# Delta attention and the FP4 feed-forward of a two-layer block as one program per engine

### What does this kernel compute?

```python
def step(carry, inp):                      # L1 attention, H=16 heads of DH=64, T=1024 tokens
    S, R = carry
    q_t, k_t, v_t, a_t, aR_t, b_t, g_t = inp
    kn = k_t / max(norm(k_t), 1e-12)
    pred = einsum('bhji,bhj->bhi', S, kn)
    r = clip(v_t - pred, -1, 1)
    S = a_t[..., None] * S
    S = S + b_t * kn[..., None] * (v_t - einsum('bhd,bhde->bhe', kn, S))[..., None, :]
    o = einsum('bhji,bhj->bhi', S, q_t)
    R = aR_t[..., None] * R
    R = R + g_t * kn[..., None] * (r - einsum('bhd,bhde->bhe', kn, R))[..., None, :]
    return (S, R), o + einsum('bhji,bhj->bhi', R, q_t)
...
def fp4(x):                                # blocks of 16 along the last axis
    scale = max(max(abs(block)) / 6, 1e-12)
    return nearest(GRID, abs(x / scale)) * sign(x) * scale
x = x + L1_attn(layernorm(x))
z = fp4(layernorm(x))                      # 4096 tokens x 256
h = silu(z @ fp4(w_gate).T) * (z @ fp4(w_up).T)     # 704 wide
out = x + fp4(h) @ fp4(w_down).T
```

### What was edited?

`chunked_delta` becomes `delta_and_feed_forward`: each engine has one program for both, without the barrier, and the feed-forward has no tiles of its own for anything large. Its weights and x lie where the delta attention's projection weights lay, and its other tiles and PSUM banks are views of the delta attention's. In the last chunk the state updates (the spread copies of U, their products and the adds onto the state M) and the transposed keys that only they use are left out. Norm and rounding of the first trip's z stand in the last period. Trips 0, 2, 4, 6 come first, which read tokens of the first half of each batch row (chunks 0 to 15), then trips 1, 3, 5, 7. In a tile the gate and up products, the silu and the product h are taken in two halves with other work between them; transposes, down product and output of a tile come two tiles behind the gate product, the rounding's second half one tile behind. GpSimd keeps only the small per-row scales. ScalarE normalises z, makes the rounding step with a Relu and copies out the result; VectorE does both rounding passes of z; the residual is added by a product with the identity.

```diff
-def chunked_delta(nc, consts):
+def delta_and_feed_forward(nc, consts, out, T, I):
...
+        LAST = NCH - 1
+        ORDER = [t for late in range(2) for t in range(late, TRIPS, 2)]
+        LATE = S // 2 // C
+        early, _ = consts["early"]
+        packed = early[:, 0:FFW]; xs = early[:, ends[0]:ends[1]].rearrange("p (b u d) -> p b u d", b=XB, u=UN)
...
+        ps_z, ps_h, ps_y = un[:, 1], [Bp[:, 0:512], Bp[:, 512:1024]], un[:, 0]
+        ps_g, ps_u = [A[:, 0:512], A[:, 512:1024]], [Cp[:], un[:, 2]]
... SyncE
-            need(sp_, added, 16 * B * NCH)
+            def load_trip(t):
+                wait_added(sp_, LATE if ORDER[t] % 2 == 0 else NCH)
+                sp_.dma_start(xs[:, t % XB], trip_rows(x_out, t)).then_inc(xs_loaded[t % XB], 16)
+
+            sp_.wait_ge(v_psum, 2 * NCH)
+            load_trip(0)
+            load_trip(1)
+            sp_.dma_start(packed, consts["ff_weights"]).then_inc(w_loaded, 16)
... GpSimd
+            def scales(t):
+                pool.wait_ge(fvar_ready, t + 1)
+                if t > 0:
+                    pool.wait_ge(zs_ready, t * UN)
+                pc.link(nc.gpsimd.tensor_tensor(frstd[:], fve[:], mhalf[:].to_broadcast([P, UN]), ALU.pow))
+                pc.link(nc.gpsimd.tensor_tensor(fnb[:], fmv[:, :, 0], frstd[:], ALU.mult))
+                nc.gpsimd.tensor_tensor(fnb[:], fnb[:], neg[:], ALU.mult).then_inc(nb_ready, 1)
... VectorE, in the period
+                carry = state and i < LAST
-                if state:
+                if carry:
                     update(i, 1, 0)
...
+                if i == LAST:
+                    trip_norm(0)          # later in the period: z_exponents(0), z_levels(0)
... VectorE, feed-forward
+            def z_levels(t):
+                dve.wait_ge(zabove_ready, t + 1)
+                c.link(nc.vector.scalar_tensor_tensor(zlevel, zabove, HALF_STEP, zratio, ALU.add, ALU.add))
+                c.link(nc.vector.scalar_tensor_tensor(zlevel, zlevel, HALF_STEP, zabove, ALU.subtract, ALU.subtract))
+                if t > 0:
+                    dve.wait_ge(zT_psum, t * 2)
+                nc.vector.tensor_tensor(in_blocks(flat(qz, "u d")), in_blocks(zlevel), per_block(zscl[:], NZ), ALU.mult).then_inc(qz_ready, 1)
...
+            for n in range(NT):
+                t, u = divmod(n, UN)
+                hidden(n, 0)
+                if n >= 1:
+                    levels(n - 1)
+                hidden(n, 1)
+                exponents(n)
+                if t + 1 < TRIPS:
+                    if u == 0:
+                        trip_norm(t + 1)
+                    elif u == 1:
+                        z_exponents(t + 1)
+                    elif u == 2:
+                        z_levels(t + 1)
+            levels(NT - 1)
... ScalarE
                 nc.scalar.copy(U[:, rec], wu[:, :, 2 + rec]).then_inc(u_ready, 1)
+                if i == LAST:
+                    return
...
+            def steps_above(n):
+                act.wait_ge(expo_ready, n + 1)
+                if n >= 2:
+                    act.wait_ge(qh_ready, n - 1)
+                nc.scalar.activation(above[:, n % 2], expo[:, n % 2], ACT.Relu, bias=below[:], scale=HALF_STEP).then_inc(above_ready, 1)
...
+            for n in range(NT):
+                t, u = divmod(n, UN)
+                more = t + 1 < TRIPS
+                silus(n, 0)
+                if n == 0:
+                    turned_outputs(LAST, 3)
+                if n >= 2:
+                    copy_hT(n - 2)
+                if u == 2 and more:
+                    z_above(t + 1)
+                silus(n, 1)
+                if n == 0:
+                    result(LAST)
+                if u == 1 and more:
+                    normalised(t + 1)
+                if u == 3 and more:
+                    copy_zT(t + 1, 0)
+                if n >= 2:
+                    tile_out(n - 2)
+                if u == 3 and more:
+                    copy_zT(t + 1, 1)
+                steps_above(n)
... TensorE
+            def down(n):
+                pe.wait_ge(hT_ready, n + 1)
+                need(pe, y_ready, n)
+                mm(ps_y[:, 0:D], ident[:], xs[:, (n // UN) % XB, n % UN, :], start=True, stop=False)
+                for k in range(IC):
+                    width = min(P, I - k * P)
+                    ins = mm(ps_y[:, 0:D], hqT[0:width, n % 2, k, :], downT[0:width, k, :], start=False, stop=(k == IC - 1))
+                ins.then_inc(y_psum, 1)
...
+                if i == LAST:
+                    transpose_z(0, 0)     # likewise transpose_z(0, 1), after inner_outputs(i, par, 3, 0)
...
+            for n in range(NT):
+                t, u = divmod(n, UN)
+                turn = u == 3 and t + 1 < TRIPS
+                gate_up(n, 0)
+                if n == 0:
+                    turned_outputs(LAST, 3)
+                if n >= 2:
+                    transpose_h(n - 2)
+                gate_up(n, 1)
+                if n == 0:
+                    for part in range(4):
+                        result(LAST, part)
+                if turn:
+                    transpose_z(t + 1, 0)
+                if n >= 2:
+                    down(n - 2)
+                if turn:
+                    transpose_z(t + 1, 1)
+            for n in (NT - 2, NT - 1):
+                transpose_h(n)
+                down(n)
```

More of the change, by code:

```diff
@@ L985, in chunked_delta @@
         LOADS, READY = 7, 6
+        LAST = NCH - 1
+        IC = -(-I // P)
+        HI = I // 2
+        NT = T // P
+        UN = 4
+        TRIPS = NT // UN
+        XB = 3
+        FFW = 2 * KD * I + IC * D
+        NZ, NB = UN * D // FP4_BLOCK, I // FP4_BLOCK
+        ORDER = [t for late in range(2) for t in range(late, TRIPS, 2)]
+        LATE = S // 2 // C
+        flat = lambda a, axes: a.rearrange(f"p {axes} -> p ({axes})")
+        early, _ = consts["early"]
+        ends = [FFW, FFW + XB * UN * D, FFW + (XB + 1) * UN * D, FFW + (XB + 2) * UN * D]
@@ new lines, in delta_and_feed_forward @@
+        zlevel = eGn[:, 0, 0:UN * D]
+        zqT = [a.rearrange("p (u k t) -> p u k t", u=UN, k=KD) for a in (flat(QT[:], "h t"), eG[:, 0, 0:UN * D])]
+        states, grams, factors_, factors_r = flat(M[:], "r h b e"), flat(gm[:], "a g q c"), flat(FSh[:], "a h k t"), flat(FRh[:], "a h k t")
+        two = lambda a: a.rearrange("p (k f) -> p k f", k=2)
+        h, qh = two(states[:, 0:2 * I]), two(states[:, 2 * I:4 * I])
+        silu, ratio, expo = (two(grams[:, 2 * i * I:2 * (i + 1) * I]) for i in range(3)); level = grams[:, 6 * I:7 * I]
@@ new lines, in delta_and_feed_forward @@
+        above = two(factors_[:, 0:2 * I]); hqT = factors_[:, 2 * I:2 * I + 2 * IC * P].rearrange("p (n k t) -> p n k t", n=2, k=IC)
+        ys = factors_r[:, 0:UN * D].rearrange("p (u d) -> p u d", u=UN)
+        fst = m.sb("fst", [P, UN, 6]); fmv = m.sb("fmv", [P, UN, 2]); fve = m.sb("fve", [P, UN]); frstd = m.sb("frstd", [P, UN]); fnb = m.sb("fnb", [P, UN])
+        neg = m.sb("neg", [P, UN]); below = m.sb("below", [P, 1]); hscl = m.sb("hscl", [P, 2, NB]); zscl = m.sb("zscl", [P, NZ]); amax = m.sb("amax", [P, NZ]); inv = m.sb("inv", [P, NZ])
@@ new lines, in delta_and_feed_forward @@
+        gu_psum = m.sem("gu_psum"); silu_ready = m.sem("silu_ready"); h_ready = m.sem("h_ready"); expo_ready = m.sem("expo_ready"); above_ready = m.sem("above_ready"); qh_ready = m.sem("qh_ready")
+        hT_psum = m.sem("hT_psum"); hT_ready = m.sem("hT_ready"); y_psum = m.sem("y_psum"); y_ready = m.sem("y_ready"); stored = [m.sem(f"stored{i}") for i in range(UN)]
+        added_late = m.sem("added_late")
+        trip_rows = lambda a, t: a[ORDER[t] * (UN * P):(ORDER[t] + 1) * (UN * P), :].rearrange("(u p) d -> p u d", p=P)
@@ L1040, in _ @@
             every_period(period)
-            need(sp_, added, 16 * B * NCH)
+            def load_trip(t):
[5 more added lines that the diff above has]
+            sp_.dma_start(packed, consts["ff_weights"]).then_inc(w_loaded, 16)
+            for t in range(TRIPS):
+                if t + 2 < TRIPS:
+                    if t > 0:
+                        sp_.wait_ge(y_ready, t * UN)
+                    load_trip(t + 2)
+                for u in range(UN):
+                    sp_.wait_ge(y_ready, t * UN + u + 1)
+                    sp_.dma_start(tile_rows(out, t, u), ys[:, u, :]).then_inc(stored[u], 16)
+            for u in range(UN):
+                sp_.wait_ge(stored[u], 16 * TRIPS)
         @block.gpsimd
@@ L1115, in _ @@
             every_period(period)
-            put_out(NCH - 1)
+            put_out(LAST)
+            for t in range(1, TRIPS):
+                scales(t)
         @block.vector
@@ L1233, in update, with trip_norm @@
                 tt(st_, Cp[:], st_, ALU.add).then_inc((s_updated, r_updated)[rec], 1)
+            def trip_norm(t):
+                b = t % XB
+                dve.wait_ge(xs_loaded[b], 16 * (t // XB + 1))
+                if t > 0:
+                    dve.wait_ge(nb_ready, t)
```

(124 more changed lines are left out.)

285 lines of the change are left out of this document (55 added, 230 removed).

### What did one profiled run look like?

The page is one execution under the profiler, slowest core; times in us unless marked ns, Lnnn a source line. Parts: engine busy times, 40 slices in busy tenths (PEclk is TensorE's granted clock), DMA queues, the critical chain, the costliest instruction groups (busy, mean ns, idle before and its releaser), DMA issues. The chain is left out here.

```text
span 3594.6 us, 144990 instructions
## 1 busy us (share of the span) xinstructions
PE 3199.4 (89%) x64390; PEld 2378.8 (66%) x64390; DVE 2525.7 (70%) x5676; ACT 1396.1 (39%) x3203; POOL 945.4 (26%) x1051
## 2 busy tenths in 40 slices
PE   6874999998699999999999999999999999758888
PEld 4654999987466666666666666666666666535555
DVE  6774111121688888888888888888888888729887
ACT  2221222221354554545555455455545545321111
POOL 2244122212222232223223323222332322211110
PEclk9886999999899999999999999999999999979999
DMA  2116666665000000000000000000000000010000
GB/s 66 47 61 204 185 184 191 187 207 175 23 9 10 8 11 9 9 10 9 10 8 11 10 8 11 8 10 8 11 10 8 11 8 8 5 48 17 24 24 14
DMA packets 98187, 168.37 MB, mean 47 GB/s; under 512 B 15400, under 2 KB 71976, under 8 KB 97312
## 3 DMA queue, kind: packets, MB, share of 16 engines
q1 hardware_dynamic: 76976, 136.07, 11.5%
q0 software_dynamic: 19440, 21.97, 4.3%
q10 hardware_dynamic: 1152, 1.06, 0.1%
HBM read 118.86 MB, written 38.09 MB: 44 GB/s over the span
## 5 line engine op out<-in xcount | busy, mean ns | idle before, releaser
L1067 POOL TENSOR_TENSOR da_M<-da_M,da_decay 128x512 f32<-128x512 f32 x256 | 261.3, 1046 | 790.4 <-DVE da_TT L1215 438.7
L1379 ACT COPY da_Ub<-da_U 32x256 f32<-32x256 f32 x1024 | 412.2, 403 | 17.2
L1210 DVE TENSOR_TENSOR da_eGn<-da_eGn,da_z 128x30 f32<-128x30 f32 (+14 forms) x960 | 328.2, 342 | 33.0
L1209 DVE TENSOR_TENSOR da_z<-da_eGn 128x30 f32<-128x30 f32 (+14 forms) x960 | 329.2, 343 | 27.6
L1671 PE MATMUL da_C<-da_Ub,da_Km 128*64 128x256 f32 x2048 | 294.6, 406 | 4.9 <-ACT da_Ub L1379 3.4
L1501 PE MATMUL da_unit<-early_buffer,da_xnT 128*128 128x512 f32 x512 | 284.9, 642 | 9.7 <-DVE da_sp L1151 6.4
L840 PEld LDWEIGHTS le_ps_qkv<-le_scr,le_up 128*128 128x128 f32 x2272 | 265.8, 193 | 4.8 <-ACT le_scr L670 1.8
L840 PE MATMUL le_ps_qkv<-le_scr,le_up 128*128 128x128 f32 x2272 | 267.8, 277 | 1.2 <-ACT le_scr L670 1.2
L1372 ACT COPY da_U<-da_A 128x256 f32<-128x256 f32 x256 | 95.4, 373 | 421.3 <-PE da_A L1642 421.2
L1509 PE MATMUL da_unit<-da_xnT,early_buffer 128*128 128x128 f32 x2048 | 242.2, 277 | 9.9 <-ACT da_eGn L1364 9.9
L1642 PEld LDWEIGHTS da_A<-da_W,da_TT 32*32 32x32 f32 x8192 | 127.5, 106 | 183.6 <-DVE da_W L1228 68.5
(11 more groups left out here) (299 smaller groups left out, 7014.3 us busy)
## 6 DMA issues: line engine op xcount, KB each, us to landing
le_up<-in_upT SPq DMA_DIRECT2D x71, 1024.0 KB, 5.0
le_scr<-moe_slots SPq DMA_DIRECT2D x71, 129.0 KB, 4.2
le_down<-in_downT SPq DMA_DIRECT2D x8, 1024.0 KB, 12.3
early_buffer<-in_x SPq DMA_DIRECT2D x16, 256.0 KB, 3.8
moe_acc<-le_y SPq DMA_DIRECT2D x32, 128.0 KB, 2.4
da_x<-moe_acc SPq DMA_DIRECT2D x128, 32.0 KB, 1.8
stream<-da_xz SPq DMA_DIRECT2D x128, 32.0 KB, 1.6
stream<-da_y POOLq DMA_DIRECT2D x128, 32.0 KB, 2.8
```

The costliest lines, as they stand in the source:

```text
L1067: ins = nc.gpsimd.tensor_tensor(st_, st_, decay[:, par, rec, 2 * g:2 * g + 2].rearrange("p a b -> p (a b)").unsqueeze(2).to_broadcast([P, ...
L1209: c.link(tt(t, Xm[:, s + 1:C, s:s + 1].to_broadcast([P, below, s]), Xm[:, s:s + 1, 0:s].to_broadcast([P, below, s]), ALU.mult))
L1210: c.link(tt(Xm[:, s + 1:C, 0:s], Xm[:, s + 1:C, 0:s], t, ALU.add))
L1379: ins = nc.scalar.copy(Ub[rows_of(b), :, :, b, :], U[rows_of(b), rec])
```

### How fast was the old version?

| what | value |
|---|---|
| time, median of 3 runs | 3606.68 us (3600.88 to 3606.81) |
| the profiled execution's own time | 3596.48 us |
| its span | 3594.6 us, mean granted TensorE clock 0.952 |
| PE busy over the span | 3199.4 us (89%) |
| DVE busy | 2525.7 us (70%) |
| ACT busy | 1396.1 us (39%) |
| POOL busy | 945.4 us (26%) |
| 3066 to 3180 us (last two periods of delta) | PE 89.06, DVE 70.61, ACT 44.50 us of 114 |
| 3180 to 3225 us (seam) | PE 9.16, DVE 7.91, POOL 10.76 us of 45, granted clock 0.59 |
| 3225 to 3400 us (feed-forward) | PE 143.88, DVE 155.48, ACT 30.70 us of 175, granted clock 0.92 |
| 3400 to 3560 us (feed-forward) | PE 133.16, DVE 138.09, ACT 30.46 us of 160, granted clock 0.95 |
| 3560 to 3595 us (end) | PE 25.76, DVE 21.73, ACT 4.92 us of 35 |

### Faster or slower?

Change in run time: -3.0%.

The kernel after the change takes 3499.06 us (median of four runs, 3494.55 to 3504.35) against 3606.74 us before in the same comparison. The ratio is 0.9702, with a 95% interval of 0.9683 to 0.9721: 107.7 us less.

A forecast was written before the change was run, and what follows sets the result against it. Serial seam work, then feed-forward tiles paced by TensorE, or by VectorE in the other trips, were taken as the bounds. 3606.7 - 51 (seam) - 48 (feed-forward) = 3508 us, between 3485 and 3540.

The forecast's parts named there:

- 51 us less at the seam: Last triangle to first feed-forward gate product: seam work done under a shorter last chunk brings that product from 3221.5 to near 3170.
- 48 us less in the feed-forward: Feed-forward from 3221.5 us on: 9.8 us a tile, 325 us with fill, last output product and drain, instead of 373.
- one behind the other in 41.5 us: Between 3180.0 and 3221.5 us: barrier, load of x, norm and GpSimd's rounding of z; all of it moves under the last chunk.
- at 35 us instead of 45: Last chunk: dropping eight state updates shortens its strictly ordered chain, though some 10 us of z work enter VectorE's gaps.
- TensorE's wait of 0.99 us: Undisturbed feed-forward tile of 9.63 us: the wait for the copy of hT, which the lag of two tiles removes.
- the residual's identity product: TensorE in each feed-forward tile: the identity product of x adds about 0.25 us.
- TensorE's own need at 9.3 us a tile: Feed-forward after the change: TensorE needs about 9.3 us a tile.
- VectorE's at 9.0 with 0.5 of waits for ScalarE: Feed-forward: VectorE needs about 9.0 us a tile with its gaps, plus 0.5 waiting for ScalarE's Relu and the silu behind it.
- 9.8 us for the mean tile: Feed-forward: TensorE and VectorE coupled take 9.8 us a tile, 314 us before fill, last output product and drain.
- the way to slower: New handshakes stall TensorE until half the tiles run at 1.2 GHz, 16 at 18.6 us: 3640 us; chance of slower 0.03.
- VectorE's pass of 2.62 us: Other feed-forward trips: VectorE sets the pace, its ratio taking 2.62 us instead of 0.89 while GpSimd rounds z; that GpSimd work goes.

### Why was the prediction right, and which sizes were off?

The forecast was 3508 us, 51 us less at the seam between delta attention and feed-forward and 48 us less in the feed-forward. Measured were 3499.06 us, with 47.0 and 59.7 us less in the profiles. So the total was 9 us too high, well inside the range, and its two terms missed by 4 and by 12 us in opposite directions; that the first took a third of the second's miss away was luck. That order and division need each other is nowhere in the forecast.

**The main cause.** Two things made the gain. At the seam, z of the first trip is normalised and rounded while TensorE works on the last chunk: with this work put back behind the last output the seam took 31.7 us more and the kernel 34.0 us more. In the feed-forward, the new order of the tiles and the new division of the work gave 59.7 us together. The new order with the old division took 351.0 us there, 22.1 us less than before; the new division in the old order took 375.7 us, 2.6 us more than before; both took 313.4 us. So 40.2 of the 59.7 us belong to neither alone, as these kernels were written. Two things limit that figure. The corner with neither is the kernel before itself, which also had another order of trips and its own tiles. And in the kernel with the new division in the old order ScalarE's Relu over z stood ahead of the next silu and held TensorE up for 3.80 us in six tiles, which with the slower work behind it is some 27 us; with that work in another place the division alone might have brought something, which was not tried.

**Seam, step by step.** The forecast had the barrier, the load of x, the norm and GpSimd's rounding one behind the other in 41.5 us, and that all of it fits under the last chunk. It does: the overlap is worth 31.7 us. It cost the last chunk next to nothing: from the end of the last triangle to the end of the last product inside the chunk it took 39.8 us with the work on z in it and 39.3 us without. The missing barrier stands for 9.2 us, by the time between the last output's DMA and the next load (13.9 us before, 4.7 us without the barrier); it was read from the traces and not tried alone.

The step that was mis-sized is the last chunk "at 35 us instead of 45". It takes 39.8 us from the end of the last triangle to the first gate product. With the state updates put back the seam was 6.1 us longer and the kernel 6.9 us slower (medians of four runs each, whose ranges overlap: 3494.55 to 3504.35 and 3503.16 to 3509.55), so dropping eight updates is worth some 6 us. Why not 10 stays open. One thing that the traces show is the clock: without the updates the granted clock of the last chunk was 0.83, with them 0.93, and the same chunk took 43.2 us in a kernel where it was 0.70. Beside the 31.7 us of the overlap, the 47.0 us hold the 15.4 us (by unrounded times) between the kernel before and the one with the seam one behind the other: 9.2 at the barrier, 4.6 in the chunk without its updates and 1.6 in the work on z, which GpSimd no longer does.

**Feed-forward: TensorE's tile.** The forecast took TensorE's wait of 0.99 us off the undisturbed tile of 9.63 us and added 0.25 for the residual's identity product. That gives 8.89; the tile after takes 8.81. This step was right.

**Feed-forward: the coupling.** The forecast put TensorE's own need at 9.3 us a tile and VectorE's at 9.0 with 0.5 of waits for ScalarE, took 9.8 us for the mean tile because the two are coupled, and 11 us for fill and drain. The mean is 9.37 us (first gate product of the first tile at 3189.09, of the last at 3479.48, over 31), and 13.6 us are left. The mis-sized term is what the coupling adds to TensorE's need: 0.5 us was put down for it, and the mean tile of 9.37 leaves it at under 0.1. That is 0.43 us a tile or 14 us in all; fill and drain took 2.6 us more than forecast. VectorE does wait for ScalarE's silu behind the Relu, 1.30 us, but in one tile of a trip between fill and drain, and TensorE runs on through that wait: TensorE is busy for 163.1 of 171 and 96.5 of 100 us. Its own waits there are for z before the transposes, 9.9 us in all, and one of 1.6 us for a copy.

**The clock.** The forecast priced the whole gain at a full clock and named a low one only as the way to slower. It played the other part: the granted clock of the feed-forward was 0.93 before and is 0.98 to 1.00. TensorE does more products now, the residual's, and yet is busy for 10 us less (306.8 to 296.5). Before, the down product behind a wait of 3.82 us took 4.40 us, against 3.05 in an undisturbed tile. So a wait taken away gave back more than its own length.

**GpSimd.** The forecast gave first place in the old pace to VectorE's pass of 2.62 us beside GpSimd's rounding. That taking this work off GpSimd pays in the new order was right: with only GpSimd's rounding of z put back the kernel was 29.2 us slower, of the 39.6 us that the whole old division costs there. That it set the pace of the old kernel is not shown. Between fill and drain TensorE's longest wait there was another, 3.82 us in six tiles, for the residual add behind VectorE's own passes over z; in the tile that GpSimd slowed it waited for the rounded h, 0.92 to 1.70 us where it waited. And without GpSimd's passes, but in the old order, the feed-forward was no shorter. The Trainium skill, in "SBUF — State Buffer", section "Who interferes with whom", says that a VectorE instruction with two inputs in SBUF contends with a GpSimd instruction that reads SBUF. The trace agrees: the pass that began at 3327.35 us, behind a GpSimd pass that ran from 3326.95 to 3329.30, took 2.71 us instead of 0.89 and ended 0.76 us after that pass.

**The way to slower.** The forecast saw it in new handshakes that stall TensorE until half of the tiles run at 1.2 GHz, 3640 us (with 16 tiles at 18.6 us and 16 at 9.3; its own mean tile of 9.8 would give 3649). It did not come true, but another way to lose the gain is near: with transposes and down product one tile behind the gate product instead of two, all else unchanged, the kernel took 3603.29 us, as long as before the change. The forecast priced the lag at the 0.99 us wait it removes. It is worth far more in this order, since VectorE rounds a tile only behind the next tile's h, and with the short lag that closes a ring through all three engines, 12.1 us long in the tile that was read. The granted clock was 0.92 from 3210 to 3450 us there, against 0.99 after the change, so it was not tiles at half clock that cost the time.

### What carries over to other kernels?

Work taken off a busy engine pays only if the order lets the others run ahead, and if it does not stand in another engine's way: here the new division brought nothing in the old order, as it was written, and 37.6 us in the new one. Choose the lag of a software pipeline by tracing the ring of waits through all engines, not by the one wait that it removes. At a seam between two stages, look first for what the second can prepare in the first one's serial tail: here that cost the chunk 0.5 us and was worth 31.7, three times what stood at the barrier.

### What did the runs show of the hardware?

- VectorE's float32 passes over 128x704 beside GpSimd's over 128x1024 took 2.50 to 2.93 us instead of 0.89, 5.5 us more for three of them. GpSimd's three took 2.35, 2.88 and 2.46 us, against 2.34, 2.34 and 1.93 in the seam before the change, where VectorE was idle, 1.1 us more: most of the loss is VectorE's.
- After a wait of 3.08 us TensorE took 1.52 us for six transposes and 2.42 us for four gate products, which take 0.82 and 1.35 us elsewhere. The mean granted clock of the stretch from 3210 to 3450 us was 0.94 in that kernel and 0.99 in the one after the change.
